# Two operands of one multiply loaded through two DMA queues: the scales' issues move from SyncE to ScalarE

### Which function is being tuned?

```python
# x, ctx: (16, 128, 1024) f32; H = 1024, I = 2752; codes int32 in 0..15, one scale for each 64 codes of a row
x = x + xattn(layernorm(x), ctx, ctx)      # softmax over heads' channels and over positions, 8 heads
Wg, Wu = NF4[gate_codes] * gate_scales, NF4[up_codes] * up_scales        # (I, H)
Wd = NF4[down_codes] * down_scales                                       # (H, I)
h = layernorm(x)
x = x + (silu(h @ Wg.T) * (h @ Wu.T)) @ Wd.T
```

### What does the change do?

The issues of the scales move to ScalarE's instruction stream. Those of tile 0 stand behind the first two exponentials, those of tile 1 behind the last copy of the attention's start, and those of tile k+1 between `make_y0(k+1)` and `make_z3(k)`, behind a wait of ScalarE for `weigh(k-1)`. SyncE is left with the codes, each tile behind its wait for `bend_z` alone.

```diff
+        def load_scales(engine, k):
+            src = scales[k] if k < FULL else half_scales
+            for h in range(2):
+                engine.dma_start(scale[k % SCALE_SLOTS][h * BLOCK:(h + 1) * BLOCK, 0:cols(k)],
+                                 src[h:h + 1, :].to_broadcast([BLOCK, cols(k)])).then_inc(scale_in[k % SCALE_SLOTS], 16)
...
-            load_codes(0)
-            load_scales(0)
-            for k in range(1, CODE_SLOTS):
+            for k in range(TILES):
+                if k >= CODE_SLOTS:
+                    sp.wait_ge(z2_ready, k - CODE_SLOTS + 1)
                 load_codes(k)
-            load_scales(1)
-            for k in range(SCALE_SLOTS, TILES):
-                if k + 1 < TILES:
-
-                    sp.wait_ge(z2_ready, k + 2 - CODE_SLOTS)
-                    load_codes(k + 1)
-
-                sp.wait_ge(w_ready, k - SCALE_SLOTS + 1)
-                load_scales(k)
...
             exp_k(0)
             exp_q(0)
+            load_scales(nc.scalar, 0)
             copy_ctxT(0)
...
             copy_expkT(1)
+            load_scales(nc.scalar, 1)
             make_z0(0)
...
                 make_z0(k + 1)
                 silu_gate(k - 2)
                 make_y0(k + 1)
+                if k + 1 < TILES and k + 1 >= SCALE_SLOTS:
+
+                    act.wait_ge(w_ready, k + 2 - SCALE_SLOTS)
+                    load_scales(nc.scalar, k + 1)
                 make_z3(k)
                 make_y1(k)
```

### Where does the old version spend its time?

The page is one execution under the profiler, slowest core; times in us unless marked ns, Lnnn a source line. Parts: engine busy times, 40 slices in busy tenths (PEclk is TensorE's granted clock), DMA queues, the critical chain, the costliest instruction groups (busy, mean ns, idle before and its releaser), DMA issues.

```text
span 355.8 us, 2569 instructions; the slowest of 8 cores (348.7 to 355.8 us)
## 1 busy us (share of the span) xinstructions
PE 278.1 (78%) x1000; PEld 203.0 (57%) x1000; DVE 280.4 (79%) x142; ACT 253.9 (71%) x127; POOL 8.8 (2%) x25
## 2 busy tenths in 40 slices
PE   2897258099679869959949949949949949949996
PEld 1894146087367556646636736727727727728762
DVE  2508769995996997898899799699699699699603
ACT  1881589994993993993993993994995896796000
POOL 2130100000000000000000000000000000000000
PEclk9999558569969989989989989989989998998998
DMA  7999949288969959959959959959969959815003
GB/s 181 286 216 322 195 141 217 94 177 268 266 152 268 287 125 271 261 156 273 229 189 268 236 184 268 217 204 256 233 207 235 258 198 228 208 23 118 2 0 119
DMA packets 7853, 71.48 MB, mean 201 GB/s; under 512 B 1184, under 2 KB 1184, under 8 KB 2208
## 3 DMA queue, kind: packets, MB, share of 16 engines
q1 hardware_dynamic: 7840, 71.31, 74.9%
HBM read 70.25 MB, written 1.05 MB: 200 GB/s over the span
## 4 chain that ended last, share of the span: by engine, by line
PE 47%; DVE 21%; ACT 19%; issue 9%; DMA 2%; SPq 0%; POOL 0%; ACTq 0%; DVEq 0%
PE pair L550 28%; PE pair L560 13%; DVE y L392 9%; DVE y L399 9%; ACT z L249 9%; ACT y L249 8%; PE pair L462 3%; DMA cs<-in_ctx 2%; PE pair L479 2%; PE pair L489 2%; DVE z L385 1%; ACT xs L241 1%; DVE z L377 0%; DVE bn L335 0%; DVE x L367 0%
## 5 line engine op out<-in xcount | busy, mean ns | idle before, releaser
L550 PE MATMUL pair<-xT,y 128*128 128x256 f32 x688 | 175.4, 419 | 56.4 <-DVE y L399 56.4
L550 PEld LDWEIGHTS pair<-xT,y 128*128 128x128 f32 x688 | 144.4, 212 | 94.1 <-DVE y L399 68.8
L249 ACT ACTIVATE y<-z 128x3072 f32<-128x3072 f32 (+1 forms) x22 | 59.9, 2721 | 50.3 <-PE pair L560 50.2
L560 PE MATMUL pair<-y,inter 128*128 128x512 f32 (+1 forms) x176 | 79.1, 592 | 0.0
L392 DVE SCALAR_TENSOR_TENSOR y<-z,y 128x3072 f32<-128x3072 f32 (+1 forms) x22 | 72.7, 3306 | 2.7 <-ACT y L249 2.4
L385 DVE SCALAR_TENSOR_TENSOR z<-code,z 128x3072 f32<-128x3072 int32 (+1 forms) x22 | 72.8, 3310 | 0.8
L399 DVE SCALAR_TENSOR_TENSOR y<-y,scale 128x3072 f32<-128x3072 f32 (+1 forms) x22 | 72.8, 3309 | 0.8
L377 DVE TENSOR_SCALAR z<-z 128x3072 f32<-128x3072 f32 (+1 forms) x22 | 38.1, 1732 | 30.7 <-ACT y L249 30.7
L249 ACT ACTIVATE z<-z 128x3072 f32<-128x3072 f32 (+1 forms) x22 | 59.7, 2715 | 0.0
L249 ACT ACTIVATE z<-code 128x3072 f32<-128x3072 int32 (+1 forms) x22 | 59.7, 2715 | 0.0
L249 ACT ACTIVATE y<-y 128x3072 f32<-128x3072 f32 (+1 forms) x22 | 59.7, 2713 | 0.0
(11 more groups left out here) (44 smaller groups left out, 68.6 us busy)
## 6 DMA issues: line engine op xcount, KB each, us to landing
code<-in_codes SPq DMA_DIRECT2D x21, 1536.0 KB, 12.8
scale<-in_scales SPq DMA_DIRECT2D x42, 768.0 KB, 9.5
cs<-in_ctx SPq DMA_DIRECT2D x2, 512.0 KB, 6.7
xs<-in_x SPq DMA_DIRECT2D x2, 512.0 KB, 8.3
code<-in_half_codes SPq DMA_DIRECT2D x1, 1024.0 KB, 12.4
scale<-in_half_scales SPq DMA_DIRECT2D x2, 512.0 KB, 5.7
out_y<-x SPq DMA_DIRECT2D x4, 256.0 KB, 2.0
```

The costliest lines, as they stand in the source:

```text
L249: return nc.scalar.activation(dst, src, ACT.Prelu, bias=b, scale=a, alpha=slope)
L550: i = pe.matmul(pGU[k % 2][:, g, :], ys[k % Y_SLOTS][:, a:a + P], xT[:, t, :], start=(t == 0), stop=(t == HT - 1))
L560: i = pe.matmul(pOut[m][h], inter[k % 2][0:rows, m * C:(m + 1) * C], ys[k % Y_SLOTS][0:rows, a + h * WIDE:a + (h + 1) * WIDE], start=(k == ...
```

### How fast was the old version?

| | |
|---|---|
| time, median of 3 runs | 356.95 us (356.69 to 357.35) |
| profiled execution, span of the slowest core (3) | 355.8 us |
| spans of the 8 cores | 348.7 to 355.8 us |
| busy: TensorE / VectorE / ScalarE | 78% / 79% / 71% |
| DMA engines busy, queue of the loads | 74.9% |
| chain that ended last: TensorE / VectorE / ScalarE / issue / DMA | 47% / 21% / 19% / 9% / 2% |

### Did it help?

Slower: a run takes 0.61% more time than it did.

| | before | changed |
|---|---|---|
| time, median of the undisturbed runs | 356.95 us | 359.1 us (358.83 and 359.36) |
| ratio, 95% interval | | 1.0061 (1.004 to 1.0082) |
| profiled execution, span of the slowest core | 355.8 us | 357.6 us (its own time 359.36) |
| spans of the 8 cores | 348.7 to 355.8 us | 352.3 to 357.6 us |
| load queues, share of 16 engines | 74.9% | 30.8% and 44.0% |

Two of the four runs of the changed kernel, 365.91 and 378.13 us, are left out: one die ran at a lower clock in them. The change costs 0.6%, some 2.2 us.

What follows compares the result with a forecast made beforehand. The prediction took a compute-only ring over two tiles, 27.4 us, to bound the kernel. Some 0.2 us reaching the end in each of 11 pairs, or 2 us, gave 359 us, range 352 to 369.

Steps and rivals of the forecast that it cites:

- the sum: Whole kernel: some 0.2 us for each of 11 pairs of tiles, or 2 us, giving 359 us.
- a ring of two tiles: Tile loop: down, y0, z3, y1, join, weigh, gate_up and down, 27.4 us for two tiles, with no transfer in it.
- Codes issued earlier buy nothing: Code loads in the tile loop: every wait in the bounding cycle is on compute, so earlier code issues gain 0 us.
- The issue is hidden under y0 in the tile that closes the ring: ScalarE, tile whose y0 waits for down: the 1.09 us issue runs during y0's 2.76 us, so z3 stays at 170.27.
- In the other tile weigh comes about 1.3 us later: Other tile of each pair: z3 moves from 181.15 to 183.6, about 1.2 us of slack goes, weigh and gate_up 1.3 us later.
- Some 0.2 us of it reach the end in each of 11 pairs: Tile loop: most of the other tile's delay is absorbed, some 0.2 us for each of 11 pairs remains, or 2 us.
- The rival of 369 us: ScalarE: issues do not overlap y0, adding 1.09 us in each of 11 pairs, 12 us; slower by over 0.2% had 0.60.
- The way to faster: TensorE: 8.86 us gate_up falls halfway to 7.1, 0.9 us from each of 11 pairs, 347 us; faster by over 0.2% had 0.22.

### Why the sum came out right, and where one step of it did not

**The main cause.** The loss of 0.6% (356.95 to about 359.1 us) is made almost wholly at one tile of 22, the last full one. There ScalarE must wait for the end of weigh(19) and then issue the last tile's two scale transfers, 1.1 us, before it may start z3(20). weigh(20) comes 13.5 us after weigh(19) instead of 10.5; TensorE was busy for the first part of this in any case, and its gate_up(20) starts 1.3 us late on core 4. No later gate_up waits for a weigh, so nothing takes this up. From weigh(19) to the end the changed kernel took 37.9 us in the mean of 8 cores when it was run again, and the kernel before 36.4. With the last tile's scales alone issued from SyncE again, and all others still on ScalarE's queue, it took 36.3 us, and the time of the kernel fell from 1.0064 (1.004 to 1.0087) to 1.0012 (0.999 to 1.0034) of the kernel before. The 1.9 us that this returned are a little more than the 1.6 of the traces; the intervals of the two ratios are wide enough for it.

**What bounds the loop: right, with one exception.** The forecast was that a ring of two tiles (down, y0, z3, y1, join, weigh, gate_up, down) of 27.4 us sets the pace and that no transfer stands in it. The weighs of two tiles lie 27.4 us apart before (12.1 + 15.3) and after (13.5 + 13.9). The exception are stretches on two of the eight cores of the changed kernel, up to seven intervals of 13.5 us in a row, in which a shorter ring of one tile set the pace (see below).

**Codes issued earlier buy nothing: right.** SyncE no longer holds a tile's codes back behind the scales. They landed in 8.5 us instead of 12.8 on the slowest core, and nobody had been waiting for them.

**The issue is hidden under y0 in the tile that closes the ring: right.** Of each pair of tiles one, whose y0 waits for down, closes the ring. On the slowest core its y0 ran from 179.63 to 182.39 us, the issue from 180.03, and z3 followed at 182.31.

**In the other tile weigh comes about 1.3 us later: right.** There y0 ends before the awaited weigh does, so the issue can't hide under y0. The interval from that weigh to the next grew from 12.1 to 13.5 us. With the wait alone in the kernel before it was 12.3; with the issue behind the wait 13.5; with twice the number of issues 14.8. So the delay is the issue that can't start before the wait is over, not the wait.

**Some 0.2 us of it reach the end in each of 11 pairs: this step failed.** The total of 2 us was near the measured 2.2, but by luck. In the loop nothing reaches the end pair by pair: the steady pairs cost the same 27.4 us, and from weigh(1) to weigh(19) the mean of 8 cores grew by 0.5 us, from 247.4 to 247.9. The step overlooked that the ring ends. In the loop a gate_up that comes 1.3 us late is made good at the next one, which waits for its weigh anyway (4.71 us before, 3.30 after on core 4). Behind gate_up(20) no such wait is left. That the last tile is a half one adds to the delay of weigh(20), as VectorE's clip and bend take 3.5 us instead of 5.1 and its interval had been 10.5 us, but this part TensorE hides behind down(18). One loss of 1.3 us on core 4, and of about 1.6 in the mean of the cores, took the place of eleven of 0.2.

**How near the loop was to a larger loss.** The wait and the issue make a second ring, of one tile: weigh, 1.1 us of issue, z3, y1, join, weigh, 13.5 us. The old ring gives each tile 13.7 us. With twice the number of issues and the same bytes the second ring took 14.8 us, it bound most tiles, and the kernel was 5.1% slower than the kernel before. The rival of 369 us, an issue added to the old ring, did not come; this second ring could have made it by another way.

**The way to faster came on two cores, and paid nothing.** A later gate_up was to even out TensorE's waits, so that the gate_up of 8.86 us came halfway down to 7.1 and the kernel to 347 us. On most cores the waits evened out only in part (on core 4 from 4.71 us and none to 3.30 and 1.18 us), and the gate_ups stayed at 8.86 and some 7.1 us. Windows over two neighbouring gate_ups of the changed kernel's core 4 (after the sums for each engine: granted clock, DMA share, GB/s):

```profile
292.23:301.09 8.86, 8.86 (x33) 7.48 (x34) 7.50 (x4) 7.71 (x3) 0.00 (x0) 0.81 0.82 178
305.70:312.87 7.17, 7.17 (x33) 6.34 (x34) 5.47 (x4) 7.17 (x4) 0.00 (x0) 1.00 0.82 178
```

The first began after 3.30 us of idle time and had 0.81 of full speed in the mean, partly at 1.2 and partly at 2.4 GHz; the second began after 1.18 us and had 2.4 GHz throughout. On core 2 the waits were even for seven tiles, 2.9 to 3.2 us each, and all seven gate_ups took 7.17 us, which is more than the forecast had hoped for. The pace was then that of the ring of one tile, 27.0 us for two tiles. But the next gate_up, after the same wait of 2.87 us, had 0.70 of full speed and took 10.18 us:

```profile
164.47:171.64 7.17, 7.17 (x33) 6.34 (x34) 5.80 (x4) 6.03 (x3) 0.00 (x0) 1.00 0.75 177
177.95:188.13 10.18, 10.18 (x33) 8.42 (x34) 8.78 (x5) 8.34 (x4) 0.00 (x0) 0.70 0.88 222
```

With it and the two longer intervals behind it the gain was gone: from weigh(1) to weigh(19) this core took 248.8 us, the longest of the eight. Why the fast stretch ended was not tried.

**What two queues were worth.** The DMA engines' share of the loads was 74.9% through one queue and 30.8 + 44.0 = 74.8% through two. The Trainium skill, DMA: Bandwidth & Descriptors, section "Issuing engines are not separate DMA queues", says that transfers issued from several engines share the same 16 DMA engines, and that issuing from several saves only the issue time of the sequencer. The shares here agree. SyncE's issue time was free to begin with, as no tile of the kernel before waited for codes or scales, so there was nothing to save, and on ScalarE it had a price.

**What stays open.** With ScalarE's wait and issues moved behind y1 the gate_up(20) delay was gone too (36.4 us from weigh(19) to the end), yet the kernel took 1.0029 (1.0002 to 1.0056) of the time before. weigh then waited for scales, up to 2.9 us, on three of eight cores of the profiled execution. Whether these waits are all of what is left wasn't tried.

### What carries over to other kernels?

Before a wait and an issue go into a computing engine's stream, compare the end of the awaited instruction with the end of the one ahead of it there: an issue overlaps computing only if its wait is over by then, and a late wait puts the whole issue on the next instruction. Write down the ring that this closes, with its length beside that of the ring that sets the pace; while the new ring is the shorter one, the delay costs nothing in the loop. Then look at the last tiles by themselves: a delay that the loop makes good at the next wait stays where no such wait follows. Take the last tile's issue out first; that one tile was worth 0.5% here.

### What did the runs show of the hardware?

- The issues of the scales cost by number and not by bytes: two issues of 768 KB took 1.11 us of ScalarE's queue, four of 384 KB 2.42 us. On SyncE two took 1.09 us. Single ones took longer, up to 1.44 us on the changed kernel's core 1.
- An issue in ScalarE's queue runs while the engine computes the instruction ahead of it (180.03 us within 179.63 to 182.39), but a wait ahead of the issue holds back what follows, though the engine is idle (from 193.5 to 194.57 us).
- A wait that is released while the next instruction stands ready adds 0.03 us (z3 at 318.44 behind a weigh that ended at 318.41).
- The same transfers landed at different speeds in the three kernels: codes in 12.3 to 13.3 us with one queue (medians of the cores), with two queues in 8.2 to 9.4 us in the changed kernel with its even 13.5 and 13.9 us, and in 8.2 to 19.5 us with 12.1 and 15.3.
- Seven gate_ups in a row, each after 2.9 to 3.2 us of waiting, had TensorE at 1.00 of full speed (2.4 GHz), and the eighth, after the same 2.87 us, had 0.70 and took 10.18 us instead of 7.17.
